# Second layer's feed-forward buffers: two neighbouring chunks side by side, no padding

### What does this kernel compute?

```python
def act_quant(x):
    scale = 127.0 / jnp.clip(jnp.max(jnp.abs(x), axis=-1, keepdims=True), 1e-05)
    return jnp.clip(jnp.round(x * scale), -128, 127) / scale
...
h = bit_linear(x, w1)                                   # 256 -> 1024
h = depthwise_conv1d(h.transpose(0, 2, 1), conv_w, conv_b)   # three taps along the tokens
h = h.transpose(0, 2, 1)
h = jax.nn.silu(h)
return bit_linear(h, w2)                                # 1024 -> 256, quantizes h per token first
```

### What was edited?

The buffers become (chunk pair, image, token, chunk within the pair): the two chunks of a pair lie next to each other for each token, and the 70th token is gone. Operations that ran over all chunks with a gap after 69 tokens now run over one flat stretch or over stretches of 68 x 2; operations on one chunk, or that put data into the old order for TensorE, step by two elements. The tap weights are stored tap by tap. The number of instructions and of elements that each one treats stays the same; the maximum now runs over two axes, four pairs and the two members of a pair.

```diff
-        conv = sb("conv", [128, HFC, 4])
+        conv = sb("conv", [128, 4, HFC])
...
-        cut = lambda i: ffn[:, i * NW:(i + 1) * NW].rearrange("p (j b t) -> p j b t", j=HFC, b=2)
+        cut = lambda i: ffn[:, i * NW:i * NW + HFC * 2 * T].rearrange("p (a b t r) -> p a b t r", a=HFC // 2, b=2, r=2)
...
+        chunk = lambda v, j: v[:, j // 2, :, :, j % 2]
+        flat = lambda v: v.rearrange("p a b t r -> p (a b t r)")
+        tokens = lambda v, t0, t1: v[:, :, :, t0:t1, :].rearrange("p a b t r -> p (a b) (t r)")
...
-                    act.activation(yc[:, j, :, 0:T], hs[:, j, :, 0:T], ACT.Identity, bias=conv[:, j, 3:4],
-                                   scale=conv[:, j, 1:2]).then_inc(F["conv_mid"], 1)
+                    act.activation(chunk(yc, j), chunk(hs, j), ACT.Identity, bias=conv[:, 3, j:j + 1],
+                                   scale=conv[:, 1, j:j + 1]).then_inc(F["conv_mid"], 1)
...
-                act.activation(z[:, :, :, 0:T], z[:, :, :, 0:T], ACT.Identity,
+                act.activation(flat(z), flat(z), ACT.Identity,
...
-                act.activation(zb[:, :, :, 0:T], z[:, :, :, 0:T], ACT.Identity,
+                act.activation(zb[:, :, :, 0:T].rearrange("p (a r) b t -> p a r b t", r=2),
+                               z.rearrange("p a b t r -> p a r b t"), ACT.Identity,
...
-                act.activation(z[:, :, :, 0:T], yc[:, :, :, 0:T], ACT.Tanh, scale=0.5).then_inc(F["tanh_made"], 1)
+                act.activation(flat(z), flat(yc), ACT.Tanh, scale=0.5).then_inc(F["tanh_made"], 1)
...
                 dve.tensor_tensor(
-                    hs[:, j0:j1, :, 0:T],
+                    hs[:, g].rearrange("p b t r -> p r b t"),
...
-            tap_weight = lambda k: conv[:, :, k:k + 1].unsqueeze(3).broadcast_to([128, HFC, 2, T - 1])
+            tap_weight = lambda k: conv[:, k].rearrange("p (a r) -> p a r", r=2).unsqueeze(2).broadcast_to([128, HFC // 2, 2 * (T - 1), 2])
...
-                dve.tensor_tensor(taps[0][:, :, :, 1:T], hs[:, :, :, 0:T - 1], tap_weight(0), ALU.mult).then_inc(F["left_made"], 1)
+                dve.tensor_tensor(taps[0][:, :, :, 1:T, :], hs[:, :, :, 0:T - 1, :], tap_weight(0), ALU.mult).then_inc(F["left_made"], 1)
...
-                dve.tensor_tensor(yc[:, :, :, 1:T], yc[:, :, :, 1:T], taps[0][:, :, :, 1:T], ALU.add).then_inc(F["conv_added"], 1)
+                dve.tensor_tensor(tokens(yc, 1, T), tokens(yc, 1, T), tokens(taps[0], 1, T), ALU.add).then_inc(F["conv_added"], 1)
...
-                rows = lambda v: v[:, :, :, 0:T].rearrange("p j b t -> p (j b) t")
-                dve.scalar_tensor_tensor(rows(z), rows(z), 1.0, rows(yc), ALU.add, ALU.mult).then_inc(F["z_made"], 1)
+                dve.scalar_tensor_tensor(flat(z), flat(z), 1.0, flat(yc), ALU.add, ALU.mult).then_inc(F["z_made"], 1)
...
-                dve.tensor_reduce(zmax[:], z[:, :, :, 0:T].rearrange("p j b t -> p b t j"), X, ALU.max,
+                dve.tensor_reduce(zmax[:].rearrange("p b t -> p (b t)"), z.rearrange("p a b t r -> p (b t) a r"), mybir.AxisListType.XY, ALU.max,
                                   apply_absolute_value=True).then_inc(F["zmax_made"], 1)
...
-                dve.tensor_tensor(z[:, :, :, 0:T], z[:, :, :, 0:T],
-                                  spread_cols[1].rearrange("p (b t) -> p b t", b=2).unsqueeze(1).broadcast_to([128, HFC, 2, T]),
-                                  ALU.mult).then_inc(BK["d"], 1)
+                zv = z.rearrange("p a b t r -> p a (b t) r")
+                dve.tensor_tensor(zv, zv, spread_cols[1].unsqueeze(1).unsqueeze(3).broadcast_to([128, HFC // 2, 2 * T, 2]), ALU.mult).then_inc(BK["d"], 1)
```

More of the change, by code:

```diff
@@ L1230, in right_tap @@
                     dve.wait_ge(BK[bank], read_after(order, bank, f"hidden{g}", p))
-                dve.tensor_tensor(taps[1][:, :, :, 0:T - 1], hs[:, :, :, 1:T], tap_weight(2), ALU.mult).then_inc(F["right_made"], 1)
+                dve.tensor_tensor(taps[1][:, :, :, 0:T - 1, :], hs[:, :, :, 1:T, :], tap_weight(2), ALU.mult).then_inc(F["right_made"], 1)
             def add_left(p):
@@ L1242, in add_right @@
                 dve.wait_ge(F["conv_added"], 2 * p + 1)
-                dve.tensor_tensor(yc[:, :, :, 0:T - 1], yc[:, :, :, 0:T - 1], taps[1][:, :, :, 0:T - 1],
+                dve.tensor_tensor(tokens(yc, 0, T - 1), tokens(yc, 0, T - 1), tokens(taps[1], 0, T - 1),
                                   ALU.add).then_inc(F["conv_added"], 1)
@@ L1961, in laid_out @@
         "conv": np.ascontiguousarray(np.concatenate(
-            [f(x["L1_ffn_conv_w"])[:, 0, :], f(x["L1_ffn_conv_b"])[:, None]], 1).reshape(HFC, 128, 4).transpose(1, 0, 2)),
+            [f(x["L1_ffn_conv_w"])[:, 0, :], f(x["L1_ffn_conv_b"])[:, None]], 1).reshape(HFC, 128, 4).transpose(1, 2, 0)),
     }
```

### What did one profiled run look like?

One profiled execution on the slowest core, in us unless ns is written; L12 is line 12 of the kernel. 1 busy time (PEld: TensorE's weight loads), 2 busy tenths in 40 slices (PEclk: granted clock), 3 DMA queues, 4 the chain that ended last, 5 costly groups with the idle time before them and its releaser, 6 DMA issues.

```text
span 832.0 us, 20790 instructions
## 1 busy us (share of the span) xinstructions
PE 761.6 (92%) x7213; PEld 700.7 (84%) x7213; DVE 595.5 (72%) x1446; ACT 458.2 (55%) x1047; POOL 384.7 (46%) x521
## 2 busy tenths in 40 slices
PE   4999999999999957999998998999999999999675
PEld 3999999999999946899997988888888888888574
DVE  1467777777778742344322468999999999999894
ACT  1455555555555440222213567788888888877452
POOL 1434545455555532222216577666666666643000
PEclk8999999999999968899998999999999999999579
DMA  5325322000000302677710000000000000000000
GB/s 177 99 66 208 61 62 26 13 8 9 9 16 9 98 15 71 195 223 205 219 46 13 13 9 8 16 15 15 14 16 14 15 14 16 15 9 8 10 13 14
DMA packets 27440, 43.27 MB, mean 52 GB/s; under 512 B 10549, under 2 KB 21722, under 8 KB 26826
## 3 DMA queue, kind: packets, MB, share of 16 engines
q1 hardware_dynamic: 17930, 33.03, 14.0%
q0 software_dynamic: 5808, 5.63, 3.1%
q10 hardware_dynamic: 3600, 3.28, 1.1%
HBM read 34.04 MB, written 7.88 MB: 50 GB/s over the span
## 4 chain that ended last, share of the span: by engine, by line
PE 55%; DVE 26%; issue 12%; DMA 4%; POOL 1%; ACT 1%; SPq 1%; DVEq 0%; ACTq 0%; POOLq 0%
PE bank_h L1553 5%; PE bank_d L1553 5%; PE bank_f L1529 4%; PE bank_e L1529 4%; PE bank_b L1516 4%; PE bank_e L1710 3%; PE bank_g L1538 3%; PE bank_c L1564 3%; PE bank_c L1722 3%; PE bank_f L1710 3%; PE bank_d L1722 3%; PE bank_c L1505 2%; PE bank_a L1505 2%; DVE diff L947 2%; DVE w L1262 2%
## 5 line engine op out<-in xcount | busy, mean ns | idle before, releaser
L497 POOL TENSOR_TENSOR qbd<-qt,consts_f 128x560 f32<-128x560 f32 x128 | 164.1, 1287 | 170.3 <-PE bank_e L1529 90.2
L644 ACT ACTIVATE prob<-diff 112x345 f32<-112x345 f32 x128 | 62.4, 488 | 34.6 <-DVE diff L947 34.5
L1553 PE MATMUL bank_h<-values,pt 69*69 69x68 f32 x1024 | 76.7, 230 | 2.0 <-ACT pt L661 1.7
L1553 PEld LDWEIGHTS bank_h<-values,pt 69*69 69x69 f32 x1024 | 72.1, 146 | 3.2 <-ACT pt L650 2.7
L1529 PEld LDWEIGHTS bank_e<-kt,qbd 128*112 128x112 f32 x640 | 72.2, 180 | 1.2
L1553 PEld LDWEIGHTS bank_d<-values,pt 69*69 69x69 f32 x1024 | 70.5, 143 | 2.2
L1529 PEld LDWEIGHTS bank_f<-kt,qbd 128*112 128x112 f32 x640 | 72.2, 180 | 0.0
L1529 PE MATMUL bank_e<-kt,qbd 128*112 128x69 f32 x640 | 71.9, 260 | 0.0
L1529 PE MATMUL bank_f<-kt,qbd 128*112 128x69 f32 x640 | 71.9, 260 | 0.0
L1553 PE MATMUL bank_d<-values,pt 69*69 69x68 f32 x1024 | 71.8, 226 | 0.0
L650 ACT ACTIVATE pt<-bank_g 69x336 f32<-69x336 f32 x128 | 57.4, 448 | 21.3 <-PE bank_g L1538 18.8
(11 more groups left out here) (205 smaller groups left out, 1901.6 us busy)
## 6 DMA issues: line engine op xcount, KB each, us to landing
w<-in_w SPq DMA_DIRECT2D x25, 512.0 KB, 3.9
w<-in_w SPq DMA_DIRECT2D x1, 4096.0 KB, 14.1
patches<-in_patches SPq DMA_DIRECT2D x16, 222.0 KB, 2.6
expert_results<-prob ACTq DMA_DIRECT2D x25, 128.0 KB
expert_rows<-x SPq DMA_DIRECT2D x16, 138.0 KB
out<-h SPq DMA_DIRECT2D x16, 138.0 KB
f_raw<-in_f SPq DMA_DIRECT2D x2, 1024.0 KB, 7.9
wqkv<-in_wqkv SPq DMA_DIRECT2D x2, 768.0 KB
```

The lines of the kernel that those rows point to most:

```text
L497: pool.tensor_tensor(qbd[u % 2][:], q.broadcast_to([128, NG, HPB, QG]), head_mask.unsqueeze(1).unsqueeze(3).broadcast_to([128, NG, HPB, QG ...
L644: act.activation(prob[u % 2][:], diff[u % 2][:], ACT.Exp, scale=DH ** -0.5).then_inc(S["prob_made"], 1)
L1553: ins = mm(heads_out[b][:, hd * (DH + 1):(hd + 1 + AHEAD) * (DH + 1)], pt[u % 2][:, i, :, :].rearrange("k g q -> k (g q)")[:, 0:T], values ...
```

### What were the times without the change?

| | |
|---|---|
| time, median of 3 (lowest to highest) | 833.74 us (833.35 to 836.14) |
| profiled execution: time, span | 833.78 us, 832.0 us |
| busy over the span: PE | 761.6 us (92%) |
| DVE | 595.5 us (72%) |
| ACT | 458.2 us (55%) |
| POOL | 384.7 us (46%) |

### Faster or slower?

The edit saved 0.84% of the run time.

| | before | after |
|---|---|---|
| median of 9 runs (lowest to highest) | 833.74 us (831.99 to 836.80) | 827.55 us (824.01 to 829.30) |
| profiled execution: time, span | 833.78 us, 832.0 us | 826.70 us, 824.9 us |
| VectorE busy | 595.5 us | 584.5 us |

The ratio is 0.9916, 95% interval 0.9895 to 0.9936: about 7.0 us faster (5.3 to 8.8); the two medians alone differ by 6.2 us. The forecast was 823.3 us, 10.5 us faster.

What follows compares the result with a forecast made beforehand. VectorE, busy 79.82 of 80 us where the change acts, was taken to set the pace. Sixteen maxima x 0.79 us = 12.6 us, less a sixth, gave 10.5 us saved: 823.3 us, range 820.5 to 829.

Steps and rivals of the forecast that it cites:

- What VectorE would save: Maximum over the chunks, 1,104 elements: from 2.06 us to about 1.27, 0.79 us less; sixteen maxima give 12.6 us.
- the two rates: VectorE's reductions: some 1.74 ns for each further element when strided, 1.0 ns an element over contiguous data.
- What would not slow down: VectorE's other operations treat as many elements as before; scaling by the maximum already runs near 1 ns an element.
- The rival with the largest price: Taps and scalings fall to strided 1.74 ns: 3.2 us a pair added, net 2.4, time near 872 us; slower: chance 0.05.
- The step that failed: VectorE's saving shortens each step, up to roughly 1.1 us; a sixth off for TensorE holding VectorE back and the ends: 10.5 us.

### Why was the prediction right in its mechanism and missed part of the size?

**The main cause.** The kernel became faster because the maximum over the chunks now reads two neighbouring values at each step instead of values 560 bytes apart: 1,289 instead of 2,059 ns, sixteen times, on the engine that set the pace. With only the order of its reads changed, so that successive values lie far apart again (1,104 bytes), and everything else of the change kept, the maximum took 2,039 ns and the kernel 833.04 us, ratio 1.0010 (0.9993 to 1.0028): the whole gain was gone.

**What VectorE would save.** The prediction took the two rates from reductions in the trace of the kernel before, and expected 1.27 us, 0.79 us less. Measured were 1.29 and 0.77 us. It also read rightly that the stride costs and not the short groups, since a contiguous reduction in groups of eight had run at the contiguous rate. It put the stride at 1,120 bytes, which is wrong: one chunk of a pair is 2 x 70 float32, 560 bytes. No term of the sum used that figure, and strides of 64 bytes (the 580 ns for 256 elements), 560 and 1,104 bytes all fit about the same price. Between 256 and 1,104 elements the strided reductions took (2,059 - 580) / 848 = 1.74 ns an element, and those with neighbours (1,289 - 415) / 848 = 1.03. The Trainium skill, "SBUF — State Buffer", section "Door 1: The DMA port swizzle", states that accesses that follow each other in one 16-byte line have full bandwidth, at two or more a line, and that each access to a new line pays. The trace agrees for two float32 at a time: 1.03 ns against 1.74.

**What would not slow down.** The rival with the largest price was that products that write every second element, or read a factor twice or in alternating pairs, fall to the strided rate. None did: the scaling by the maximum took 1,292 ns (1,291 before), a tap 1,282 (1,282), the scaling out of PSUM 426 to 445 (427 to 444).

**The step that failed: how much of the saving reaches the end.** The forecast let a step shorten by all that VectorE saves, up to the 1.1 us by which TensorE's busy time fell short of the step, and took a sixth off: 10.5 of 12.6 us. The measured gain is 7.0 us (5.3 to 8.8). That share of the saving was the term sized too large, in two places.

In the steady part a step fell from 21.07 to 20.50 us, 0.57 of 0.77 us (0.59 us as the mean of ten steps, 5.9 us together). TensorE's idle share was the wrong measure of the room. What counted was one wait: before, VectorE came 0.62 us after the end of the hidden product that it next scales. With 0.77 us saved it comes too early, and that scaling starts 0.19 us later behind the one ahead of it, held by a chain of TensorE's that VectorE itself had released 3 us before. With half of the maximum left out (714 ns) the step stayed at 20.50 us and the scaling started 0.77 us later instead of 0.19, so this chain, and not VectorE's amount of work, now ends last there. Filling the wait with another instruction didn't pay: the step became 20.92 us, as a chain over GpSimd and ScalarE then came last, in which one small product of GpSimd's, now under VectorE's two taps, took 2.36 us instead of 0.19.

In the last steps the forecast counted five more maxima with the same share, and the profiled run gained nothing there (84.31 us from the twelfth maximum on, 83.85 us before). Two of TensorE's second feed-forward products took 3.62 and 3.35 us instead of 1.94, at a granted clock of 0.50 and 0.55 of 2.4 GHz, about the lower of its two levels, and the chain that ended last runs through both. With the same idle products added to both kernels, so that all these products took 1.9 us, the changed one was 4.6 us shorter there, of which an estimated 2.7 us are the shorter maxima. The changed kernel with one VectorE instruction moved, without added idle products and with one slow product as in the kernel before, took 80.69 us there, 3.2 us less, though the move may have a part in that. So the saving exists, and in the profiled run the lower clock took it back. A smaller piece is ScalarE's rounding down, which steps by two elements now: the forecast took that to be off the path, but it became 0.09 us longer and lies three times on the path there. Not settled is whether the change itself brings the lower clock: TensorE waited 3.25 us before each of the two slow products, but behind an equal wait the changed kernel with only the order of the maximum's reads undone ran such a product in 1.94 us:

```profile
811.17 1.94 PE L1819 MATMUL bank_b<-f,w 128*69 128x256 bf16 x16 [3.25 <-ACT w L837]
```

With idle products added to the changed kernel alone the time moved within its uncertainty (ratio 0.9901 against 0.9916, overlapping intervals).

### What carries over to other kernels?

A reduction whose innermost step jumps by a large stride (here 560 bytes) is worth a layout in which two successive values are neighbours. VectorE's elementwise operations over the same buffers gained nothing from it and lost nothing; on ScalarE two that step by two elements became longer (489 to 504 ns and 1,205 to 1,298 ns), so these have to be looked up too. When the busiest engine is made faster, its gain ends at the next wait, not at the other engines' idle share: look in the timeline how long before its use each operand of that engine was ready, and the smallest of these margins inside the loop is what can be had (here 0.62 us of room and 0.57 us gained). Before an instruction is moved into a gap, look also at what it pushes another engine's work under. Steps at the end of a pipeline, in which TensorE waits, are counted apart.

### What did the hardware show beyond that?

Two adjacent float32 are enough for the full rate of a reduction (1.03 ns an element), and the form over two axes costs nothing by itself: over 1,104 elements it takes 1,289 ns, as the elementwise product over as many (1,292 ns). The same form with the four distant pairs innermost takes 2,039 ns. Equal products of TensorE near the end took 1.94 us at a granted clock of 1.00 or some 3.4 to 3.6 us at 0.50 to 0.55, in kernels that differ little and with equal waits of 3.25 us before them; where such a product lies on the path, that alone moves the time by some 1.5 us. And a product of GpSimd's over 69 x 2 elements took 0.19 us ahead of VectorE's two taps and 2.36 us when it began under them, ending with the second.
